# Attention and mixture-of-experts block: eleven DRAM planes for the experts' outputs in place of eight

**Profiler page.** How to read it: one execution, slowest core, us unless ns; L and a number is a source line. 1 busy time by engine, 2 the same in 40 slices (tenths; PEclk the granted TensorE clock), 3 DMA queues, 4 the chain that set the end, 5 groups by cost and what they waited for, 6 DMA issues and landing times.

```text
span 401.3 us, 6449 instructions
## 1 busy us (share of the span) xinstructions
PE 313.0 (78%) x1843; PEld 218.1 (54%) x1843; DVE 253.8 (63%) x743; ACT 168.0 (42%) x416; POOL 265.0 (66%) x316
## 2 busy tenths in 40 slices
PE   3979699995679998289999998866996789815820
PEld 1967588884535665156666775543664546602300
DVE  5844376665786667656667666762884657574573
ACT  2743577763347786034344443321442232100163
POOL 4436687878333344277787787687878788785274
PEclk9998999997589999589999999995999969976975
DMA  8600023332489996044545596856658464728524
GB/s 238 215 28 27 27 86 102 118 105 79 89 226 400 403 405 272 7 113 148 155 132 127 181 276 181 278 152 236 119 186 265 107 228 60 256 26 239 205 78 131
DMA packets 47277, 67.29 MB, mean 168 GB/s; under 512 B 12624, under 2 KB 33104, under 8 KB 47248
## 3 DMA queue, kind: packets, MB, share of 16 engines
q1 hardware_dynamic: 39200, 57.16, 42.0%
q0 software_dynamic: 7680, 8.92, 11.0%
q10 hardware_dynamic: 368, 0.86, 0.7%
HBM read 37.30 MB, written 25.43 MB: 156 GB/s over the span
## 4 chain that ended last, share of the span: by engine, by line
PE 32%; POOL 30%; issue 13%; DVE 11%; DMA 8%; ACT 3%; POOLq 1%; SPq 1%; ACTq 0%; DVEq 0%
POOL ffn_plane L644 15%; POOL xg L624 8%; PE bank L961 4%; PE bank L859 4%; PE bank L881 3%; PE bank L884 3%; DMA ffn_plane<-eo,place 3%; PE bank L937 2%; PE bank L939 2%; PE bank L938 2%; DMA x_sb<-in_x 2%; DMA xg<-token_table,idx 2%; POOL fin_rstd L665 1%; POOL rstd L598 1%; PE bank L726 1%
## 5 line engine op out<-in xcount | busy, mean ns | idle before, releaser
L644 POOL DMA_INDIRECT ffn_plane<-eo,place x64 | 89.9, 1405 | 20.7 <-issue 18.9
L624 POOL DMA_INDIRECT xg<-token_table,idx x64 | 69.5, 1086 | 26.5 <-issue 16.5
L1151 ACT ACTIVATE gelu<-bank 128x512 f32<-128x512 f32 x64 | 38.2, 597 | 82.9 <-PE bank L939 78.3
L961 PEld LDWEIGHTS bank<-w_down,hid 128*128 128x128 f32 x512 | 59.1, 192 | 6.2 <-issue 4.9
L961 PE MATMUL bank<-w_down,hid 128*128 128x128 f32 x512 | 60.3, 276 | 1.8 <-issue 1.7
L1535 DVE TENSOR_TENSOR hid<-gelu,bank 128x512 f32<-128x512 f32 x64 | 43.9, 686 | 19.8 <-PE bank L939 19.5
L937 PE MATMUL bank<-xgT_hi,w_gu_hi 128*128 128x512 f16 x128 | 50.5, 394 | 1.5 <-DVE xgT_lo L1509 1.5
L938 PE MATMUL bank<-xgT_lo,w_gu_hi 128*128 128x512 f16 x128 | 50.4, 394 | 0.0
L939 PE MATMUL bank<-xgT_hi,w_gu_lo 128*128 128x512 f16 x128 | 50.1, 392 | 0.0
L612 POOL TENSOR_TENSOR early<-early 128x512 f32<-128x512 f32 x16 | 21.0, 1314 | 35.3 <-ACT early L1127 35.3
L1509 DVE TENSOR_TENSOR xgT_lo<-bank,xgT_hi 128x512 f16<-128x512 f32 x16 | 11.1, 691 | 26.6 <-ACT xgT_hi L1146 26.6
(11 more groups left out here) (246 smaller groups left out, 699.1 us busy)
## 6 DMA issues: line engine op xcount, KB each, us to landing
ffn_plane<-hid SPq DMA_DIRECT2D x16, 1024.0 KB, 16.3
w_gu<-in_w_experts SPq DMA_DIRECT2D x16, 512.0 KB, 4.1
xT<-ffn_plane SPq DMA_DIRECT2D x16, 512.0 KB, 6.1
early<-ffn_plane SPq DMA_DIRECT2D x14, 512.0 KB, 6.5
w_down<-in_w_experts SPq DMA_DIRECT2D x16, 256.0 KB, 2.9
x_sb<-in_x SPq DMA_DIRECT2D x8, 256.0 KB, 5.1
xT_now<-xT SPq DMA_DIRECT2D x16, 128.0 KB, 2.0
token_table<-xr SPq DMA_DIRECT2D x16, 128.0 KB, 1.9
```

What stands on the lines that cost most here:

```text
L624: nc.gpsimd.indirect_dma_start(out=xg[:, k, t, :], out_offset=None, in_=table[:, :], in_offset=bass.IndirectOffsetOnAxis(ap=idx[:, n, t:t ...
L644: nc.gpsimd.indirect_dma_start(out=planes[plane_of(n)][:, :], out_offset=bass.IndirectOffsetOnAxis(ap=place[:, n, t:t + 1], axis=0), in_=e ...
L961: last = nc.tensor.matmul(made, hid[:, k, c, t * P:(t + 1) * P], w_down[:, k, c * P:(c + 1) * P], start=c == 0, stop=c == IC - 1)
L1151: nc.scalar.activation(gelu[:, c % 2, :], bank[2 + c % 2][:, :], ACT.Gelu, scale=1.0 / W_UP).then_inc(gelu_done, 1)
```

**Starting point.**

| what | value |
|---|---|
| time, median of 3 runs | 403.56 us (402.25 to 403.62) |
| the profiled execution's own time | 403.5 us |
| its span | 401.3 us |
| busy share: PE, DVE, ACT, POOL | 78%, 63%, 42%, 66% |
| chain that ended last, largest lines | POOL L644 15%, POOL L624 8% |
| DMA rate from 145 to 155 us | 408 GB/s |
| DMA rate from 155 to 165 us | 90 GB/s |
| `DVE xn L1487`, additions of planes | 28, median 1218 ns |

**Computes.**

```python
# x: (16, 256, 128) float32, 4096 tokens of width 128
x = x + layernorm(attn(layernorm(x)))       # causal attention, q, k, v batch-normalised
h = layernorm(x)                            # tokens (4096, 128)
scores = softmax(h @ gate_w.T).T            # 16 experts
topk_weight, topk_idx = top_k(scores, 512)  # each expert takes 512 tokens
xg = h[topk_idx]
eo = ((gelu(xg @ Wg.T) * (xg @ Wu.T)) @ Wd.T) * topk_weight[..., None]
flat_out = zeros_like(h).at[topk_idx].add(eo)       # several experts may add to one token
shared = (gelu(h @ Sg.T) * (h @ Su.T)) @ Sd.T
return x + layernorm(flat_out + shared)
```

**Modification.** The last six experts get a plane each, so eleven planes are zeroed, written and loaded. The zeros of two of them are sent right after the first loads. A plane is loaded and added one expert earlier than before (five experts after its last writer, not six). VectorE adds the first nine planes; TensorE sums the tenth, `hsum` and the eleventh. The two buffers stay two.

```diff
-    SHARES = ((0, 1), (2, 3), (4, 5), (6, 7), (8, 9), (10, 11), (12, 14), (13, 15))
+    SHARES = ((0, 1), (2, 3), (4, 5), (6, 7), (8, 9), (10,), (11,), (12,), (13,), (14,), (15,))
...
+        EARLY_ZEROS = 2
+        ON_VECTOR = NPL - 2
+
+        def added_at(m):
+            return closing(m) + 5
...
+            sp.wait_ge(zeros_set, 1)
+            for m in range(EARLY_ZEROS):
+                for b in range(2):
+                    zero(m, 2 * b, 2 * b + 2)
...
-            sp.wait_ge(zeros_set, 1)
-            for m in range(NPL):
+            for m in range(EARLY_ZEROS, NPL):
                 for b in range(2):
                     zero(m, 2 * b, 2 * b + 2)
...
                 for m in range(NPL - 1):
-                    if e == closing(m) + 6:
+                    if e == added_at(m):
                         load_plane(m)
             for m in range(NPL - 1):
-                if closing(m) + 6 > E:
+                if added_at(m) > E:
                     load_plane(m)
...
-            def sum_before(b):
+            for b in range(8):
                 if b % 2 == 0:
-                    pe.wait_ge(plane_added, 4 * (NPL - 2) + b // 2 + 1)
-                nc.tensor.matmul(bank[b][:, :], ident[:, :], hsum[:, 4 * b:4 * b + 4, :], start=True, stop=False)
-
-            for b in range(4):
-                sum_before(b)
+                    pe.wait_ge(plane_loaded[ON_VECTOR % 2][b // 2], 16 * (ON_VECTOR // 2 + 1))
+                nc.tensor.matmul(bank[b][:, :], ident[:, :], arrived[ON_VECTOR % 2][:, 4 * b:4 * b + 4, :],
+                                 start=True, stop=False)
+            for b in range(8):
+                if b % 2 == 0:
+                    pe.wait_ge(plane_added, 4 * (ON_VECTOR - 1) + b // 2 + 1)
+                nc.tensor.matmul(bank[b][:, :], ident[:, :], hsum[:, 4 * b:4 * b + 4, :], start=False, stop=False)
             for i, (lo, hi) in enumerate(LAST_LOADS):
                 pe.wait_ge(sum_loaded[i], 16)
                 for b in range(lo // 4, hi // 4):
                     nc.tensor.matmul(bank[b][:, :], ident[:, :], arrived[(NPL - 1) % 2][:, 4 * b:4 * b + 4, :],
                                      start=False, stop=True).then_inc(summed, 1)
-                    if b + 4 < 8:
-                        sum_before(b + 4)
...
-            ADD_AFTER = 6
             ADDS = {}
-            for m in range(NPL - 1):
-                if closing(m) + ADD_AFTER <= E:
+            for m in range(ON_VECTOR):
+                if added_at(m) < E:
                     for seg in range(4):
-                        ADDS.setdefault(closing(m) + ADD_AFTER + seg // 2, []).append((m, seg))
+                        ADDS.setdefault(added_at(m) + seg // 2, []).append((m, seg))
...
-            for m in range(NPL - 1):
-                if closing(m) + ADD_AFTER > E:
+            for m in range(ON_VECTOR):
+                if added_at(m) >= E:
                     for seg in range(4):
                         add_plane(m, seg)
```

More of the change, by code:

```diff
@@ L402, in _, with zero @@
                 sp.dma_start(w_down[:, e, :], w_experts[e, :, GU:]).then_inc(down_loaded[e], 16)
+            def zero(m, lo, hi):
+                rows = planes[m].rearrange("(q r) d -> q (r d)", q=P).rearrange("q (b n) -> q b n", n=1024)
+                sp.dma_start(rows[:, lo:hi, :], zeros.unsqueeze(1).to_broadcast([P, hi - lo, 1024])).then_inc(zeroed, 16)
+            sp.wait_ge(zeros_set, 1)
+            for m in range(EARLY_ZEROS):
+                for b in range(2):
+                    zero(m, 2 * b, 2 * b + 2)
             def load_now(n, k):
@@ L421, in body @@
                     sp.dma_start(xT[:, ds(256 * n, 256)], xrT[:, kk, :]).then_inc(xrT_kept[kk], 16)
-            def zero(m, lo, hi):
-                rows = planes[m].rearrange("(q r) d -> q (r d)", q=P).rearrange("q (b n) -> q b n", n=1024)
-                sp.dma_start(rows[:, lo:hi, :], zeros.unsqueeze(1).to_broadcast([P, hi - lo, 1024])).then_inc(zeroed, 16)
             sp.wait_ge(xT_ready, NG)
```

**Predicted.** GpSimd was taken to bound the kernel at the end of the experts, with VectorE's additions replacing that path after the change. The sum was 403.56 + 5 - 1 = 407.5 us, range 403.0 to 411.0.

**Outcome.** Change in run time: +4.1%.

The changed kernel took 419.54 us (median of 4 runs, 416.73 to 421.43) against 403.27 us before, a ratio of 1.0411 with a 95% interval of 1.036 to 1.0462. It is 16 us slower. The profiled execution of it is the quickest of its four, 416.73 us, so the spans differ by less: 414.5 us against 401.3.

A forecast was written before the change was run, and what follows sets the result against it.

The forecast's parts named there:

- The first finished bank: At the tail, the first finished bank moves from 373.5 to about 378.5 us, 5 us later.
- GpSimd saves 7 us or more, as twelve of its parts write in place of adding: At the end of the experts, 12 parts at 0.60 us less; expert 15 should land near 360 us.
- VectorE's additions take the place of that path, and the last load begins near 371 us: Behind expert 15, VectorE's 14 parts at 1.22 us replace GpSimd's path; the last load begins at 371, before at 369.86.
- Eight products of the running sum cost some 4 us: On TensorE ahead of the last plane's first product, eight products of `hsum` at about 0.5 us each.
- The tenth plane is there near 374 or 375, and only the running sum's products follow: In the tail, plane 9 loads after plane 7's addition, near 366, arriving near 374 or 375; then eight `hsum` products.
- Faster sums from there on return 0.5 to 1 us: From the first finished bank on, faster sums give back 0.5 to 1 us.
- The zeros cost nothing: Well ahead of the first expert, 2 MB more zeros take 5 us while DMAs fall idle at 155 us.

**Why the prediction was wrong.**

The forecast was 407.5 us, slower by 4, and never above 411; it came to 419.5. The direction was right and the size wrong by 12 us. The last load began where the forecast had it; what failed is the price of TensorE's sum behind it. The first finished bank was put at about 378.5 us of the span and came at 387.8, 9.3 us later. The other 2.8 us are the distance between the profiled execution (416.73 us, the quickest of four) and the median, and no trace shows them.

**The main cause.** Eight float32 products for the tenth plane and eight for the running sum, put on TensorE ahead of the first finished bank, take 9.15 and 6.87 us. In the changed kernel they run from 370.92 to 386.94 us of the span, and the final layernorm can't begin before. With only this part of the change made to the kernel before, its eight planes kept, the time was 410.98 us against 402.21. With the eleven planes, the early zeros and the earlier additions kept, but the tenth plane added on VectorE and TensorE's sum as it was, it was 409.53 against 402.98. Both together gave 419.54 against 403.27. So the sum on TensorE is some 9 to 10 of the 16 us, and the planes some 6.5.

**GpSimd saves 7 us or more, as twelve of its parts write in place of adding: right.** A part that writes takes 0.96 us where one that adds takes 1.56, and GpSimd's last part ended at 357.00 us in place of 367.11. The twelve parts themselves took 6.3 us less, not 7.2, as single parts take longer in either kernel; the rest is that experts 12 and 13, which write in both, took 2.2 us less and that expert 11's parts began 2.0 us earlier.

**VectorE's additions take the place of that path, and the last load begins near 371 us: right in the moment, half right in the reason.** It began at 370.84, 0.08 us behind the last addition. VectorE had 14 parts left behind expert 15, as forecast, but the kernel before had left it ten and not eight; its timeline has two and four of them right behind the last scaling, and four more from 364.46 us on, one by one:

```profile
352.54 2.37 DVE L1487 TENSOR_TENSOR xn<-xn,xT 128x1024 f32<-128x1024 f32 x2
...
354.83 4.62 DVE L1487 TENSOR_TENSOR xn<-xn,early 128x1024 f32<-128x1024 f32 x4
```

And the loads were just as tight. In windows of the changed kernel's trace (TensorE, weight loads, VectorE, ScalarE, GpSimd busy; granted clock; DMA share; GB/s):

```profile
366.00:371.00 5.00, 0.08 (x1) 0.11 (x1) 4.58 (x4) 0.00 (x0) 0.00 (x0) 0.50 1.03 410
371.00:376.00 5.00, 5.00 (x7) 2.12 (x8) 0.00 (x0) 0.00 (x0) 0.00 (x0) 0.59 1.00 378
376.00:381.00 5.00, 5.00 (x13) 2.28 (x12) 0.00 (x0) 0.00 (x0) 0.00 (x0) 1.00 0.59 241
```

The DMA engines were full, at 410 GB/s, while planes were loaded. With the tenth plane on VectorE and seven eighths of the additions of four planes left out, the time was 411.2 us, no less than 409.5 with all of them; counted from the last scaling of expert 15, which came 3.9 us later in that execution, the first bank was read 2.1 us earlier. With seven eighths of these loads left out too, the time was 399.8. A kernel with these loads cut and all additions kept wasn't run. Page "DMA: Bandwidth & Descriptors" of the Trainium skill, section "Specifications", gives a limit of about 358 GB/s for HBM (the DRAM here) to one core, as half of what a stack gives to two, and 435 GB/s for the SBUF ports. The trace of this kernel, which runs on one core, goes over the first, with 410 GB/s in a window in which planes were read from DRAM, and stays under the second; the measurement decides.

**Eight products of the running sum cost some 4 us: wrong, 6.87 us.** I took the two instructions in a timeline row for two products. They are one product: for eight banks the trace has 16 instructions, each 0.43 us at the full granted clock, so a bank costs 0.86 us. A float16 product of the same width is one instruction and follows the one before after 0.21 to 0.22 us. That is a factor of four. Page "FP8 and Floating Point Precision" of the Trainium skill, section "TensorE Precision Notes", says that true FP32 takes four passes through the array; the trace agrees.

**The tenth plane is there near 374 or 375, and only the running sum's products follow: wrong, the step that cost most.** I gave its arrival, and no time for its own products. Its first part was there at 370.79; with a part every 1.29 us, as measured where the additions were cut, I estimate the whole of it for 374.7, as forecast. But its 16 instructions took until 380.07, some 5 us longer. Part of this is the clock: after 18.57 us of idleness TensorE began at the lower of its two levels, 1.2 GHz (granted clock 0.50 from 371 to 375 us), with the weight loads 0.86 us apart until 375.2, and 0.43 apart from there on at 2.4 GHz. At 0.43 us each the 16 would have taken 6.9 us, so the clock cost some 2.3 us. Before, the same slow start lay at 365.8 us, ahead of the last plane's arrival, and was hidden. The last plane's own first product, 0.87 us, wasn't in the sum either.

**Faster sums from there on return 0.5 to 1 us: about right, 0.4 us.** From the first bank's reading to the end are 26.7 us, 27.1 before.

**The zeros cost nothing: right for the path.** The experts did begin later: ScalarE took up the eighth expert's tokens at 238.32 us, against 235.85 before, and between 236.9 and 238.3 us in all five traces with eleven planes and early zeros. But the last scaling of expert 15 began at 352.39 against 352.27, so the delay was made up among the last eight experts. With all zeros behind the gate in place of two planes' ahead of attention, and the tenth plane on VectorE in both, the eighth expert's tokens came at 242.29 us against 237.33, which suggests that the zeros do delay the first experts, but the ratios to the kernel before were 1.0229 and 1.0189, with overlapping intervals.

What the planes cost without the sum on TensorE, 6.5 us, I had at about 1 (the last load at 371 in place of 369.86). With the tenth plane added on VectorE the first bank was read at 380.30 us, against 374.17: the running sum was complete so late that the four banks of it that TensorE takes ahead, 5.89 us, came onto the path. How much of this belongs to adding one expert earlier wasn't tried by itself.

**What to carry to other kernels.**

Price every instruction that a change puts ahead of the first result which the tail waits for, also those whose operands arrive late, and count instructions per product from a row where the number of products is known. Work that starts the moment its data lands is not hidden behind the landing. When a path is shortened by splitting data into more buffers in DRAM, every split adds a write of zeros, a load and an addition; here 10 us less on GpSimd were worth nothing, since loads at 5.2 us a plane and additions at 4.9 us a plane stood right behind. And before two executions are compared at the end of a kernel, compare when they reach a point that the change hasn't touched; here they differed there by up to 5.5 us.

**What the hardware showed beyond the expectation.**

- A float32 product with 512 moving columns costs 0.86 us of TensorE at the full clock, in two instructions; a float16 one 0.21 to 0.22 us.
- After 18.57 us of idleness TensorE's weight loads for such products came about 0.86 us apart for the first 4.3 us, then 0.43 apart, with a granted clock of 0.50 from 371 to 375 us and 1.00 from 376 us on.
- An indirect write of one part takes GpSimd mostly 0.96 us and an accumulating one mostly 1.56 us, in both kernels; single ones take up to 1.96 and 2.6 us. So the choice also sets how fast GpSimd gets on to the next gather.
- Executions of one kernel lie up to 5 or 6 us apart: 416.7 to 421.4 us for the changed kernel, 396.8 to 402.4 with additions and loads cut, 399.9 to 404.6 for the kernel before. In the traces the difference arises between the eighth and the last expert: with additions and loads cut, ScalarE took up the eighth expert's tokens at 237.0 us and the last one's at 339.8, where with whole loads it was 237.3 and 334.4, and no cut load or addition had come yet. The cause is open.
